# A graph layer's slice fetches, first column chunk and comparisons moved between the blocks of one kernel

### Which function is being tuned?

```python
xn = _layernorm(x)
x = x + gnn(xn, src, dst) + mix(xn)             # first edge list; linear attention
xn = _layernorm(x)
# second edge list, 4 heads x 4 experts
h = (xn @ W_gat).reshape(M, HEADS, NUM_EXPERTS)
a_src = (h * att_src).sum(-1)
a_dst = (h * att_dst).sum(-1)
e = leaky_relu(a_src[src] + a_dst[dst], 0.2)
ee = exp(e - segment_max(e, dst)[dst])
alpha = ee / (segment_sum(ee, dst)[dst] + 1e-16)
agg = segment_sum(h[src] * alpha[:, :, None], dst) + b_gat
scores = _layernorm(agg, ln_gamma, ln_beta).reshape(M, HEADS, NUM_EXPERTS).mean(1)
w, which = softmax of the two best scores, their experts
out = x + sum over experts of gate * (gelu(xn @ W1[e] + b1[e]) @ W2[e] + b2[e])
```

### What was edited?

The 49 slice fetches go from the third block's GpSimd stream to the end of the second block's, behind the last fetch of the first edge list; they wait for the slices' places and the sorted list. The fetch of the first column's a_dst (`adst0`) and the 32 gathers of chunk 0 go from the fourth block to the end of the third block's GpSimd stream, behind the scatters. The two comparisons, which were placed in group 5 and behind the last group, are placed in groups 2 and 6 (counted from zero), and what follows each is placed one group later. Some buffers and semaphores are declared further out for that, and two semaphores are joined in one.

```diff
@@ second block, GpSimd, behind the loop of its fetches
+            pool.wait_ge(win2_known, 1)
+            pool.wait_ge(sorted2_out, 16)
+            flat = sorted_dram[1].rearrange("(o n) -> o n", o=1)
+            for h in range(2):
+                for b in range(HALF[h], HALF[h + 1]):
+                    pool.indirect_dma_start(win2[:, b, :], None, flat,
+                                            bass.IndirectOffsetOnAxis(ap=win2_at[:, b:b + 1], axis=1)).then_inc(win2_in[h], 16)
@@ second block, VectorE, segments(0)
-                    r.did(dve.tensor_copy(win2_at, base2))
+                    r.step(dve.tensor_copy(win2_at, base2))
+                    dve.nop().then_inc(win2_known, 1)
@@ third block
         NG = B // GR
+        PLACES_AT = (2, NG - 1)
@@ third block, GpSimd
-            flat = sorted_dram[1].rearrange("(o n) -> o n", o=1)
-            for h in range(2):
-                for b in range(HALF[h], HALF[h + 1]):
-                    pool.indirect_dma_start(win2[:, b, :], None, flat,
-                                            bass.IndirectOffsetOnAxis(ap=win2_at[:, b:b + 1], axis=1)).then_inc(w_in[h], 16)
+            pool.memset(adst0[:], 0.0).then_inc(w_fill, 1)
             pool.wait_ge(z_out, 16 * (SLOTS * HEADS // 512))
...
+            pool.wait_ge(x_out, 16 * (2 + 2 * NG))
+            pool.wait_ge(w_start, 2)
+            pool.wait_ge(w_fill, 4)
+            pool.indirect_dma_start(adst0[:], None, adst_dram, bass.IndirectOffsetOnAxis(ap=first_i, axis=0),
+                                    bounds_check=NP - 1, oob_is_err=False).then_inc(m_first, 16)
+            for c in range(KC):
+                pool.indirect_dma_start(rec[:, 0, c, :], None, node_dram,
+                                        bass.IndirectOffsetOnAxis(ap=src2[:, c:c + 1], axis=0)).then_inc(gath2[0], 16)
@@ third block, VectorE
-                if g == NG - 2:
-                    places_of(0)
-                if g == NG - 1:
-                    filled_of(0)
+                if g in PLACES_AT:
+                    places_of(PLACES_AT.index(g))
+                if g - 1 in PLACES_AT:
+                    filled_of(PLACES_AT.index(g - 1))
                 if 0 <= g - 2 < NG:
                     heads(g - 2)
-            places_of(1)
-            filled_of(1)
@@ third block, TensorE
-                if b == (NG - 2) * GR - 1:
-                    next_starts(0)
+                for h in range(2):
+                    if b == PLACES_AT[h] * GR - 1:
+                        next_starts(h)
             heads(B - 1)
-            next_starts(1)
@@ fourth block, GpSimd
-            pool.indirect_dma_start(adst0[:], None, adst_dram, bass.IndirectOffsetOnAxis(ap=first_i, axis=0),
-                                    bounds_check=NP - 1, oob_is_err=False).then_inc(m_first, 16)
-            for k in range(NCH):
+            for k in range(1, NCH):
                 after(pool, m_term, k - RING + 1)
```

More of the change, by code:

```diff
@@ L198, in gps_kernel @@
     win2_at = spare[:, 128:128 + B].bitcast(I32)
+    win2 = big[:, 0:B * P].bitcast(I32).rearrange("p (b w) -> p b w", w=P)
+    HALF = (0, B // 2 + 1, B)
+    DONE = (0, B // 2, B)
+    adst0 = sb("adst0", [P, HEADS])
+    win2_in = [sem("win2_0_in"), sem("win2_1_in")]
+    gath2 = [sem(f"gath2_{r}") for r in range(RING)]
+    m_first = sem("m_first")
     kvks = sb("kvks", [P, 4 * P])
@@ L778, in gps_kernel @@
         g_seen, w_in = sem2("g_seen"), sem2("w_in")
-        w_prev, w_open, w_next = sem2("w_prev"), sem2("w_open"), sem2("w_next")
+        w_turned, w_open, win2_known = sem2("w_turned"), sem2("w_open"), sem2("win2_known")
         f_mm, f_neg, f_exp, f_v, f_k, f_q, f_kv, f_one = (
@@ L967, in _ @@
                 if s == JOIN0:
-                    nc.tensor.matmul(p_turn[:, 0:1], down[:], dst2[:, SLOTS - 1:SLOTS], start=True, stop=True).then_inc(w_prev, 1)
+                    nc.tensor.matmul(p_turn[:, 0:1], down[:], dst2[:, SLOTS - 1:SLOTS], start=True, stop=True).then_inc(w_turned, 1)
                 if s == JOIN0 + 2:
                     pe.wait_ge(w_open, 1)
-                    nc.tensor.matmul(p_turn[:, 1:2], up[:], opens[:, 0:1], start=True, stop=True).then_inc(w_next, 1)
+                    nc.tensor.matmul(p_turn[:, 1:2], up[:], opens[:, 0:1], start=True, stop=True).then_inc(w_turned, 1)
         @block.vector
@@ L1035, in segments @@
                 if n == 2:
-                    dve.wait_ge(w_prev, 1)
+                    dve.wait_ge(w_turned, 1)
                     r.step(dve.tensor_tensor(opens[:, 0:1], dst2[:, 0:1], p_turn[:, 0:1], ALU.not_equal))
@@ L1042, in segments @@
                 if n == 4:
-                    dve.wait_ge(w_next, 1)
+                    dve.wait_ge(w_turned, 2)
                     r.step(dve.tensor_tensor(through, ident[:, P - 1:P], p_turn[:, 1:2], ALU.add))
@@ L1252, in gps_kernel @@
         NG = B // GR
+        PLACES_AT = (2, NG - 1)
         assert NG * GR == B
-        HALF = (0, B // 2 + 1, B)
-        DONE = (0, B // 2, B)
         zeros = sb3("zeros", [P, 512])
@@ L1265, in gps_kernel @@
         prod = sb3("x_prod", [P, GR, 2, HE])
-        win2 = big[:, 0:B * P].bitcast(I32).rearrange("p (b w) -> p b w", w=P)
         bound = sb3("bound", [P, B], I32)
@@ L1276, in gps_kernel @@
         x_node, x_out, z_out = sem3("x_node"), sem3("x_out"), sem3("z_out")
-        w_in = [sem3("w0_in"), sem3("w1_in")]
         w_start, w_end, w_ready, w_fill = (sem3(n) for n in ("w_start", "w_end", "w_ready", "w_fill"))
@@ L1369, in places_of @@
                 n = hi - lo
-                dve.wait_ge(w_in[h], 16 * n)
+                dve.wait_ge(win2_in[h], 16 * n)
                 below = win2[:, lo:hi].bitcast(F32)
@@ L1522, in gps_kernel @@
         rank_ = tail(B, EXPERTS).rearrange("p (b e) -> p b e", e=EXPERTS)
-        adst0 = sb4("adst0", [P, HEADS])
         ends4 = sb4("t_ends", [P, 4, NV])
@@ L1531, in gps_kernel @@
         p_c, p_d = p_t
-        gath = [sem4(f"m_gath{r}") for r in range(RING)]
-        m_first, m_back = sem4("m_first"), sem4("m_back")
+        m_back = sem4("m_back")
         m_step, m_score, m_arg, m_exp, m_term, m_val, m_line = (
@@ L1634, in _ @@
                                             bass.IndirectOffsetOnAxis(ap=src2[:, k * KC + c:k * KC + c + 1], axis=0)
-                                            ).then_inc(gath[k % RING], 16)
+                                            ).then_inc(gath2[k % RING], 16)
             for j in range(2):
@@ L1697, in scores @@
             def scores(k):
-                act.wait_ge(gath[k % RING], 16 * KC * (k // RING + 1))
+                act.wait_ge(gath2[k % RING], 16 * KC * (k // RING + 1))
                 after(act, m_arg, k - 1)
```

### What does the profiler show before the change?

One profiled execution on the slowest core, in us unless ns is written; L12 is line 12 of the kernel. 1 busy time (PEld: TensorE's weight loads), 2 busy tenths in 40 slices (PEclk: granted clock), 3 DMA queues, 4 the chain that ended last, 5 costly groups with the idle time before them and its releaser, 6 DMA issues. The chain is left out here.

```text
span 3122.9 us, 26562 instructions
## 1 busy us (share of the span) xinstructions
PE 1992.8 (64%) x6842; PEld 1310.5 (42%) x6842; DVE 1460.6 (47%) x3805; ACT 1003.3 (32%) x2368; POOL 2024.6 (65%) x2096
## 2 busy tenths in 40 slices
PE   1772588888876767775726888888889888700000
PEld 1661355555554545554713544454445444500000
DVE  8559666666667777664712122212221222221229
ACT  8563333343444443641511222222222222210100
POOL 0001677777777777775767777777777777777540
PEclk9555799999998888876558999999999999855555
DMA  3003333333334444447331121122121211211326
GB/s 108 1 1 91 96 102 103 105 104 102 104 103 114 116 116 121 120 117 91 72 85 21 32 39 32 34 39 39 32 39 27 39 32 38 40 27 18 80 61 223
DMA packets 185819, 223.69 MB, mean 72 GB/s; under 512 B 66416, under 2 KB 149577, under 8 KB 185540
## 3 DMA queue, kind: packets, MB, share of 16 engines
q0 software_dynamic: 80000, 130.79, 20.4%
q1 hardware_dynamic: 105668, 91.19, 9.3%
HBM read 172.67 MB, written 49.17 MB: 71 GB/s over the span
## 5 line engine op out<-in xcount | busy, mean ns | idle before, releaser
L1633 POOL DMA_INDIRECT big<-node_dram,src x1024 | 992.6, 969 | 319.9 <-issue 311.5
L857 POOL DMA_INDIRECT g_rows<-y_dram,lists x880 | 857.6, 975 | 279.1 <-issue 252.0
L870 PE MATMUL g_sum<-g_rows,g_hot 128*128 128x257 f32 x1760 | 521.1, 447 | 265.9 <-DMA g_rows<-y_dram,lists 260.6
L991 DVE TENSOR_TENSOR big<-big,g_sum 128x257 f32 x880 | 371.8, 423 | 363.1 <-PE g_sum L870 273.8
L1662 PE MATMUL f_h<-pair,big 128*128 128x512 f32 (+1 forms) x832 | 400.4, 637 | 209.4 <-ACT pair L1726 121.9
L870 PEld LDWEIGHTS g_sum<-g_rows,g_hot 128*128 128x128 f32 x1760 | 362.3, 217 | 389.1 <-DMA g_rows<-y_dram,lists 317.7
L1675 PE MATMUL f_y<-big 128*128 128x256 f32 x1568 | 388.4, 389 | 0.7 <-DVE big L1789 0.7
L1789 DVE TENSOR_TENSOR big<-f_y,big 128x256 f32<-128x256 f32 x147 | 62.7, 426 | 629.5 <-PE f_y L1677 526.3
L1662 PEld LDWEIGHTS f_h<-pair,big 128*128 128x128 f32 x832 | 168.3, 215 | 417.5 <-issue 195.2
L1675 PEld LDWEIGHTS f_y<-big 128*128 128x128 f32 x1568 | 286.4, 190 | 103.7 <-issue 71.3
L1732 ACT ACTIVATE big<-f_h,b1c 128x512 f32<-128x512 f32 (+1 forms) x208 | 136.8, 663 | 474.8 <-PE f_h L1662 474.3
(11 more groups left out here) (319 smaller groups left out, 2567.5 us busy)
## 6 DMA issues: line engine op xcount, KB each, us to landing
big<-delta_dram SPq DMA_DIRECT2D x49, 384.0 KB, 4.8
delta_dram<-big SPq DMA_DIRECT2D x36, 512.0 KB, 3.0
big<-node_dram,src POOLq DMA_INDIRECT x1024, 2.4
g_rows<-y_dram,lists POOLq DMA_INDIRECT x880, 2.8
value_dram<-m_stream SPq DMA_DIRECT2D x32, 384.0 KB, 2.3
y_dram<-big SPq DMA_DIRECT2D x6, 1028.0 KB, 6.4
big<-in_x_dram SPq DMA_DIRECT2D x6, 1024.0 KB, 9.7
big<-in_x_dram SPq DMA_DIRECT2D x48, 128.0 KB
```

Of the source, the lines that this page charges most:

```text
L857: pool.indirect_dma_start(rowsg[:, t % G, :], None, y_dram, bass.IndirectOffsetOnAxis(ap=idx1[:, t:t + 1], axis=0)).then_inc(gath[n % STEP ...
L870: nc.tensor.matmul(p_sum[j][:, 0:YW], hot[:, t % G, :], rowsg[:, t % G, :], start=True, stop=True).then_inc(g_mm, 1)
L991: dve.tensor_tensor(a, a, p_sum[j][:, 0:YW], ALU.add).then_inc(g_sum, 1)
L1633: pool.indirect_dma_start(rec[:, k % RING, c, :], None, node_dram, bass.IndirectOffsetOnAxis(ap=src2[:, k * KC + c:k * KC + c + 1], axis=0 ...
```

### How fast was the old version?

| | |
|---|---|
| time, median of 3 runs | 3130.22 us (3127.65 to 3132.0) |
| profiled execution, its own time | 3124.63 us |
| span of the profiled execution | 3122.9 us |
| TensorE busy | 1992.8 us (64%) |
| VectorE busy | 1460.6 us (47%) |
| ScalarE busy | 1003.3 us (32%) |
| GpSimd busy | 2024.6 us (65%) |
| fetches into g_rows (L857), GpSimd | 857.6 us busy, x880 |
| gathers of node rows (L1633), GpSimd | 992.6 us busy, x1024 |

### What was expected?

The prediction took GpSimd's chain of fetches, scatters and gathers as bound, with block ends holding every engine: the fourth block opens 89 us later, 13 return, 76 stay, giving 3206 us, range 3178 to 3230.

### What happened to the run time?

Run time went up by 2.3%.

The changed kernel takes 3199.81 us (median of 4 runs, 3196.56 to 3201.67) against 3128.93 us for the kernel before (4 runs): the ratio is 1.0226, with a 95% interval of 1.0208 to 1.0244, or 70.9 us more. The profiled execution took 3201.67 us, its span is 3199.8 us.

The account below looks back on a forecast made before the run.

Parts of the forecast that it names:

- Only 18 of the fetches' 66 us are hidden, the third block opens 56 us later.: Second block's end: moved fetches run from 1460 to about 1526; with 8 us of block end, third block opens at about 1534.
- The scatters start at about 1597, end at 1661.: Third block, GpSimd: scatters wait for four groups of node rows, written 62 us after opening, then take 64 us; before, start 1549.4.
- The first chunk adds 41 us and the block's end 8; the fourth block opens 89 us later.: Third block's end: 32 gathers at 1.27 us follow the scatters; the last block opens at about 1711 instead of 1622.
- 13 us come back in the fourth block.: Fourth block: ScalarE no longer waits 11.4 us for the second chunk; gathers gain no more; some 13 us return.
- 3206 us.: Whole kernel: forecast time, with range 3178 to 3230 and chance 0.94 of being slower.
- The strongest way to the other side, that a block's end does not hold the other engines,: Both block ends: scatters end near 1606, first chunk starts some 17 us sooner, time 3113 us; chance of faster 0.04.
- 76 were forecast: Whole kernel: net us added, the fourth block's 89 us later opening less the 13 us that return.

### Why the prediction came out right, and where its sizes were off

The main cause: the end of each program block holds all engines until GpSimd's stream is through, and the change lengthens that stream at both ends. With the comparisons moved in each of them, the kernel took 3167.6 us with the slice fetches moved and chunk 0 left in place, 3161.1 with chunk 0 moved and the fetches left in place, 3134.1 with neither and 3199.8 with both. In the changed kernel's trace VectorE stands for 51.1 us at the second block's end, where it stood for 0.3, and for 87.7 us at the third's, where it stood for 46.3.

Step by step:

- *Only 18 of the fetches' 66 us are hidden, the third block opens 56 us later.* It opened 55.1 us later. The mechanism is right, but that the number was met is in part luck. The fetches took 60.9 us in their new place and not 66, and they started at 1464.0 and not at 1460, because GpSimd ended the first edge list 3.9 us later in this trace (1463.69 against 1459.75). The traces of the four other kernels that were run have that end 0.9 to 6.2 us later than before, most of all the one with the comparisons alone, so it is run-to-run spread as far as is known. Counted from that end, the block opened 51.1 us later (69.4 against 18.3). That the hidden part is what the other engines still had to do, and not a share of each fetch, was shown with the comparisons and 8 of the 49 fetches moved: these 10 us of fetches ended 8.7 us before the opening, VectorE's wait there stayed at 0.3 us, and the kernel took 3120.6 us, where it took 3134.1 with the comparisons alone and 3130.6 unchanged.
- *The scatters start at about 1597, end at 1661.* They started at 1594.9 and ended at 1660.1. They were bound by the fourth group of node rows, at 1594.0, while GpSimd idled for 61 us. Most of the fetches had been free in their old place: they ran while GpSimd would have had to wait for node rows anyhow. With the comparisons moved, the scatters start 61.8 us after the block's opening with no fetch in the block, 63.1 with 41 of them and 73.0 with all 49, so only the last eight cost about their own 10 us there.
- *The first chunk adds 41 us and the block's end 8; the fourth block opens 89 us later.* The chunk with its first-column fetch took 41.1 us, the block's end 7.0, and the opening came 86.2 us later.
- *13 us come back in the fourth block.* The mechanism held: ScalarE's wait for the second chunk (11.4 us before) is gone, and VectorE reaches the first chunk 78.3 us after the opening instead of 90.5. But over the whole fourth block only 9.3 us came back (1500.6 to 1491.3), and 10 to 11 in the kernels that differ in chunk 0 alone. So this term was too large by 3.7 us, as the fetches' 66 was by 5. The gathers had no more to give: GpSimd's waits for a free place in its ring rose from 8.4 to 49.8 us.
- *3206 us.* The median is 3199.8, 6 below the forecast, and the medians differ by 70.9 us. The spans of the two profiled runs differ by 86.2 - 9.3 = 76.9 us, where 76 were forecast, and that these two agree is luck: 5 us too many for the fetches stand against the 3.9 us by which the first edge list ended later and the 3.7 us too many that were to come back. The profiled run of before, with 3124.63 us, lay 4.3 under its median and that of after 1.9 over, which is the 6 us between 76.9 and 70.9.
- *The strongest way to the other side, that a block's end does not hold the other engines,* is ruled out by the two waits above, and by the kernel with chunk 0 alone put back: there VectorE's wait at the third block's end fell from 87.7 to 43.6 us.

The Trainium skill says on the page "Perfetto Trace Analysis", in the section "DMA Instruction — SWDGE (GPSIMD)", that a GpSimd DMA's row ends when its descriptors are made and not when the data has moved. The traces agree that the row's end is not the data's: a gather's row lasts 0.94 us and its data lands 2.4 us after issue. That lag of about 1.5 us can be part of a block's end, but is too small to be all of its 7 us; what a block's end waits for was not tried.

### What carries over to other kernels?

Before work is moved ahead across a boundary that all engines share, subtract only what its engine idles there (18 us here, of which 8 go to the boundary itself when this engine comes last); everything beyond it is paid by every engine, less what the work had cost in its old place (49 fetches moved opened the next block 50 to 53 us later and shortened it by 13 to 16: 33.5 us more; 8 moved: 13.4 us less). Look at what the work ran beside in its old place: a fetch that fills a wait its engine would have anyway is nearly free (41 of them held the scatters up by 1.3 us), and a chunk gathered sooner gains little where its consumer, through a ring, sets the pace (here 9 to 11 us for 41 us of gathers).

### What did the runs show of the hardware that was not expected?

Where GpSimd came last at a block's end, 4.3 to 9.0 us passed from the end of its last DMA row to the opening of the next block, with no compute engine at work (at the third block's end 8.7 before, 7.0 in the changed kernel, 4.3 with chunk 0 left in place, 9.0 with the fetches left in place; at the second block's end 8.2 in the changed kernel). What makes the difference is open.

One scatter in each kernel, of 49, took 2.96 to 3.68 us where the median is 0.97, and one fetch took 3.09 to 4.25 us, where the median is 0.94, in the four kernels that fetch in the third block. Each of these ten long rows overlaps one of VectorE's two long comparisons (3.4 to 3.6 us) and ends 0.8 to 0.9 us after it; in the kernel before, for the fetch:

```profile
1531.93 3.96 POOL L1318 DMA_INDIRECT big<-sorted_dram,bst  x1 [0.30 <-issue]
```

```profile
1531.59 3.49 DVE L1372 TENSOR_TENSOR big<-big,bound 128x3200 f32<-128x3200 f32 x1
```

In the two kernels where all 49 fetches run in the second block, the first comparison had no GpSimd work beside it, and no fetch was over 1 us. So some 3 of the 5 us by which the fetches took less there are this one row. That the comparison holds up the row is what the coincidence says; no run moved the comparison alone out of the way.
